# Layer 1's attention on eight cores: denominators turned to 128x8 by small transfers, product on GpSimd, scores and sums in another order

### What does this kernel compute?

```python
q = _apply_rope((x @ w_q).reshape(B, S, N_HEAD, HEAD_DIM).transpose(0, 2, 1, 3))
k = _apply_rope((x @ w_k).reshape(B, S, N_KV_HEAD, HEAD_DIM).transpose(0, 2, 1, 3))
v = (x @ w_v).reshape(B, S, N_KV_HEAD, HEAD_DIM).transpose(0, 2, 1, 3)
k = jnp.repeat(k, N_GROUP, axis=1)
v = jnp.repeat(v, N_GROUP, axis=1)
scores = jnp.einsum('bhqd,bhkd->bhqk', q, k) * scale
attn = jax.nn.softmax(scores, axis=-1)
out = jnp.einsum('bhqk,bhkd->bhqd', attn, v)
out = out.transpose(0, 2, 1, 3).reshape(B, S, D_MODEL)
return out @ w_o
```

### What does the change do?

The matrix `E2` and the `total` matmul go. A window's four rows of partial sums go through DRAM into a tile `sm` of 128x16; VectorE adds the halves and takes the reciprocal of 128x8; the result goes through DRAM and comes back spread over 64 rows for each head (`bc`); GpSimd makes the product. `pavc` and `bc` are double-buffered. TensorE's order is now by periods of three key tiles: scores of the group of one, scores of the group of two, values of three tiles; sums are held back until three quads or more are finished, or the window ends. ScalarE's program is the same but for the name of the list.

```diff
 def sp_ra(sp, K):
     B = K.ra
-    for n, (jp, v, w) in enumerate(R_WINS):
+
+    def queries(n):
+        jp, v, w = R_WINS[n]
         u = 2 * jp + v
-        if n == 0:
-            sp.dma_start(out=B.E[:], in_=K.caps["E2"][:]).then_inc(B.s_e, 16)
         if n >= 2:
             sp.wait_ge(B.s_s, r_group_of(NT * (n - 1) - 1) + 1)
         sp.dma_start(out=B.qw[n % 2][:], in_=K.qT1f[128 * u:128 * u + 128,
                                                   512 * w:512 * w + 512]).then_inc(
             B.s_lq[n % 2], 16)
 
+    def turned(n):
+        sp.wait_ge(B.s_psm, n + 1)
+        sp.dma_start(out=K.sums1[n % 2][:], in_=B.part[0:128:32, :]).then_inc(B.s_row, 16)
+        sp.wait_ge(B.s_row, 16 * (n + 1))
+        sp.dma_start(out=B.sm[:].rearrange("p (r j) -> p r j", j=4),
+                     in_=K.sums1[n % 2].rearrange("r (p j) -> p r j", j=4)).then_inc(
+            B.s_sml, 16)
+
+    def spread(n):
+        sp.wait_ge(B.s_rc, n + 1)
+        sp.dma_start(out=K.recs1[n % 2].rearrange("h (p j) -> p h j", j=4),
+                     in_=B.rc[:].rearrange("p (h j) -> p h j", j=4)).then_inc(B.s_rcs, 16)
+        if n >= 2:
+            sp.wait_ge(B.s_ao, n - 1)
+        sp.wait_ge(B.s_rcs, 16 * (n + 1))
+        for h in range(2):
+            sp.dma_start(out=B.bc[n % 2][64 * h:64 * h + 64, :],
+                         in_=K.recs1[n % 2][h:h + 1, :].to_broadcast([64, 512])).then_inc(
+                B.s_bc[n % 2], 16)
+
+    queries(0)
+    queries(1)
+    for n in range(len(R_WINS)):
+        turned(n)
+        spread(n)
+        if n + 2 < len(R_WINS):
+            queries(n + 2)
+
 
 def pe_ra(pe, K):
     B = K.ra
     A = K.a1
-    groups = r_groups()
+    periods = (len(R_GROUPS) + 1) // 2
 
     def scores(k):
-        i0, cnt = groups[k]
+        i0, cnt = R_GROUPS[k]
         if k >= 2:
             pe.wait_ge(B.s_exp, k - 1)
         for i in range(cnt):
@@ -1462,68 +1500,66 @@
                                 tile_position=(64 * ii, 0))
         ins.then_inc(B.s_s, 1)
 
-    def values(k, i, n, kt):
+    def values(i):
+        n, kt = divmod(i, NT)
         v = R_WINS[n][1]
-        pt = B.PT[k % R_NPT]
         if kt == 0 and n:
             pe.wait_ge(B.s_pav, n)
         for ii in range(2):
             gr = 2 * v + ii
-            o = 1024 * i + 512 * ii
+            k, o = r_cols(i, ii)
             ins = pe.matmul(B.PAV[64 * ii:64 * ii + 64, :],
-                            A.V[:, 256 * kt + 64 * gr:256 * kt + 64 * gr + 64], pt[:, o:o + 512],
+                            A.V[:, 256 * kt + 64 * gr:256 * kt + 64 * gr + 64],
+                            B.PT[k % R_NPT][:, o:o + 512],
                             start=(kt == 0), stop=(kt == NT - 1), tile_position=(0, 64 * ii),
                             skip_group_check=True)
         if kt == NT - 1:
             ins.then_inc(B.s_av, 1)
 
-    def sums(i):
-
-        n, kt = divmod(i, NT)
-        if kt == 0 and n:
+    def sums(q):
+        n, j = divmod(q, NT // 2)
+        if j == 0 and n:
             pe.wait_ge(B.s_psm, n)
         for r in range(4):
-            k = r_group_of(i + r // 2)
-            o = 1024 * (i + r // 2 - groups[k][0]) + 512 * (r % 2)
+            k, o = r_cols(2 * q + r // 2, r % 2)
             ins = pe.matmul(B.PSM[32 * r:32 * r + 32, :], B.ones32[:],
-                            B.PT[k % R_NPT][:, o:o + 512], start=(kt == 0), stop=(kt == NT - 2),
-                            tile_position=(0, 32 * r), skip_group_check=True)
+                            B.PT[k % R_NPT][:, o:o + 512], start=(j == 0),
+                            stop=(j == NT // 2 - 1), tile_position=(0, 32 * r),
+                            skip_group_check=True)
         ins.then_inc(B.s_sm, 1)
 
-    def total(n):
-
-        pe.wait_ge(B.s_part, n + 1)
-        pe.matmul(B.PSM[:], B.E[:], B.part[:], start=True, stop=True).then_inc(B.s_tot, 1)
-
     pe.wait_ge(B.s_c, 1)
-    pe.wait_ge(B.s_e, 16)
     scores(0)
-    scores(1)
-    for k, (i0, cnt) in enumerate(groups):
-        if k + 2 < len(groups):
-            scores(k + 2)
-        pe.wait_ge(B.s_exp, k + 1)
-        for i in range(cnt):
-            values(k, i, *divmod(i0 + i, NT))
-        for i in range(i0, i0 + cnt):
-            n, kt = divmod(i, NT)
-            if kt == 3 and n:
-                total(n - 1)
-            if kt == 7:
-                for m in range(i - 7, i, 2):
-                    sums(m)
-            elif kt % 2 == 1 and kt > 7:
-                sums(i - 1)
-    total(len(R_WINS) - 1)
+    i = 0
+    q = 0
+    for m in range(periods):
+        if 2 * m + 1 < len(R_GROUPS):
+            scores(2 * m + 1)
+        pe.wait_ge(B.s_exp, 2 * m + 1)
+        if 2 * m + 2 < len(R_GROUPS):
+            scores(2 * m + 2)
+        else:
+            pe.wait_ge(B.s_exp, len(R_GROUPS))
+        end = 3 * m + 2 if 2 * m + 2 < len(R_GROUPS) else R_KTS
+        while i < end:
+            values(i)
+            i += 1
+            if i % NT == 0:
+                while 2 * q < i:
+                    sums(q)
+                    q += 1
+        if i // 2 - q >= 3:
+            while 2 * q + 1 < i:
+                sums(q)
+                q += 1
 
 
...
 def dve_ra(v, K):
     B = K.ra
     c = K.dve
     v.memset(B.ones32[:], 1.0).then_inc(B.s_c, 1)
+    for n in range(len(R_WINS)):
+        v.wait_ge(B.s_av, n + 1)
+        if n >= 2:
+            v.wait_ge(B.s_ao, n - 1)
+        v.tensor_copy(B.pavc[n % 2][:], B.PAV[:]).then_inc(B.s_pav, 1)
+        v.wait_ge(B.s_sm, NT // 2 * (n + 1))
+        v.tensor_copy(B.part[:], B.PSM[:]).then_inc(B.s_psm, 1)
+        v.wait_ge(B.s_sml, 16 * (n + 1))
+        v.tensor_tensor(B.tot[:], B.sm[:, 0:8], B.sm[:, 8:16], OP.add).then_inc(*c.up())
+        v.wait_ge(*c.now())
+        v.reciprocal(B.rc[:], B.tot[:]).then_inc(B.s_rc, 1)
+
+
+def pool_ra(g, K):
+    B = K.ra
     for n, (jp, vv, w) in enumerate(R_WINS):
-        v.wait_ge(*c.now())
-        v.wait_ge(B.s_av, n + 1)
-        v.tensor_copy(B.pavc[:], B.PAV[:]).then_inc(B.s_pav, 1)
-        v.wait_ge(B.s_sm, NT // 2 * (n + 1))
-        v.tensor_copy(B.part[:], B.PSM[:]).then_inc(B.s_part, 1)
-        v.wait_ge(B.s_tot, n + 1)
-        v.tensor_copy(B.sums[:], B.PSM[:]).then_inc(B.s_psm, 1)
-        v.wait_ge(B.s_psm, n + 1)
-        v.reciprocal(B.recip[:], B.sums[:]).then_inc(*c.up())
-        v.wait_ge(*c.now())
-        v.tensor_tensor(K.aoT1[2 * jp + vv][:, 512 * w:512 * w + 512], B.pavc[:], B.recip[:],
-                        OP.mult).then_inc(*c.up())
+        g.wait_ge(B.s_pav, n + 1)
+        g.wait_ge(B.s_bc[n % 2], 32 * (n // 2 + 1))
+        g.tensor_tensor(K.aoT1[2 * jp + vv][:, 512 * w:512 * w + 512], B.pavc[n % 2][:],
+                        B.bc[n % 2][:], OP.mult).then_inc(B.s_ao, 1)
 
 
 
...
+    K.sums1 = [nc.dram_tensor(f"sums1_{i}", [4, 512], F32, kind="Internal").ap()
+               for i in range(2)]
+    K.recs1 = [nc.dram_tensor(f"recs1_{i}", [2, 512], F32, kind="Internal").ap()
+               for i in range(2)]
...
     B.ones32 = sc.sb("l1_ones32", [128, 32], BF16)
-    B.E = sc.sb("l1_E2", [128, 128], F32)
-    B.sums, B.pavc, B.recip, B.part = (
-        sc.sb("l1_" + nm, [128, 512], F32) for nm in ("sums", "pavc", "recip", "part"))
-    (B.s_c, B.s_e, B.s_lq, B.s_s, B.s_exp, B.s_av, B.s_sm, B.s_pav, B.s_psm, B.s_part,
-     B.s_tot) = sems(nc, "l1a", "c e lq*2 s exp av sm pav psm part tot").values()
+    B.pavc, B.bc = ([sc.sb(f"l1_{nm}{i}", [128, 512], F32) for i in range(2)]
+                    for nm in ("pavc", "bc"))
+    B.part = sc.sb("l1_part", [128, 512], F32)
+    B.sm = sc.sb("l1_sm", [128, 16], F32)
+    B.tot, B.rc = (sc.sb("l1_" + nm, [128, 8], F32) for nm in ("tot", "rc"))
+    (B.s_c, B.s_s, B.s_exp, B.s_av, B.s_sm, B.s_pav, B.s_psm, B.s_row, B.s_sml, B.s_rc, B.s_rcs,
+     B.s_ao, B.s_lq, B.s_bc) = sems(
+        nc, "l1a", "c s exp av sm pav psm row sml rc rcs ao lq*2 bc*2").values()
...
     pool_fin_weights(g, K)
+    pool_ra(g, K)
```

More of the change, by code:

```diff
@@ L1422, in r_groups, with r_cols @@
     return out
+R_GROUPS = r_groups()
 def r_group_of(i):
     return 2 * (i // 3) + (i % 3) // 2
+def r_cols(i, ii):
+    k = r_group_of(i)
+    o = 1024 * (i - R_GROUPS[k][0]) + 512 * ii
+    return k, o
 def sp_ra(sp, K):
     B = K.ra
-    for n, (jp, v, w) in enumerate(R_WINS):
+    def queries(n):
+        jp, v, w = R_WINS[n]
         u = 2 * jp + v
-        if n == 0:
-            sp.dma_start(out=B.E[:], in_=K.caps["E2"][:]).then_inc(B.s_e, 16)
         if n >= 2:
@@ L1520, in act_ra @@
 def act_ra(a, K):
     B = K.ra
-    groups = r_groups()
-    for k, (i0, cnt) in enumerate(groups):
+    for k, (i0, cnt) in enumerate(R_GROUPS):
         a.wait_ge(B.s_s, k + 1)
         if k >= R_NPT:
-            j0, jc = groups[k - R_NPT]
+            j0, jc = R_GROUPS[k - R_NPT]
             a.wait_ge(B.s_sm, (j0 + jc - 1) // 2 + 1)
@@ L1760, in _consts_host @@
     c["Eq4"] = eq4
[L1761 to L1764, removed]
     for v in range(2):
```

### What did one profiled run look like?

The page is one execution under the profiler, slowest core; times in us unless marked ns, Lnnn a source line. Parts: engine busy times, 40 slices in busy tenths (PEclk is TensorE's granted clock), DMA queues, the critical chain, the costliest instruction groups (busy, mean ns, idle before and its releaser), DMA issues.

```text
span 5080.1 us, 79400 instructions; the slowest of 8 cores (5067.3 to 5080.1 us)
## 1 busy us (share of the span) xinstructions
PE 4204.1 (83%) x28196; PEld 1373.8 (27%) x28196; DVE 1711.3 (34%) x2256; ACT 3975.9 (78%) x3302; POOL 257.5 (5%) x338
## 2 busy tenths in 40 slices
PE   6777777878778899986998978888888888888888
PEld 3311111111132333333444422222222222222223
DVE  5641212212157233357773721112121111111123
ACT  4689999999921899954222489999999999999990
POOL 0140000000000000021002300000000000000001
PEclk9956565555678999998999999999999999999999
DMA  4164000000022200045233100000000000000007
GB/s 117 38 91 52 1 1 1 1 1 1 1 85 76 51 17 26 33 149 199 103 109 113 53 22 6 5 5 5 5 5 5 5 5 5 5 5 5 6 3 265
DMA packets 92882, 213.71 MB, mean 42 GB/s; under 512 B 13401, under 2 KB 48346, under 8 KB 90846
## 3 DMA queue, kind: packets, MB, share of 16 engines
q1 hardware_dynamic: 70014, 139.95, 8.4%
q0 software_dynamic: 22496, 68.70, 5.9%
HBM read 161.15 MB, written 82.58 MB: 48 GB/s over the span
## 4 chain that ended last, share of the span: by engine, by line
ACT 41%; PE 32%; issue 17%; DVE 5%; DMA 3%; POOL 1%; ACTq 1%; DVEq 0%; POOLq 0%; SPq 0%
ACT l_PT L1528 26%; ACT l0a_PT L534 14%; PE l0f_PS L944 4%; PE l0f_PAV L958 4%; PE l_PLH L1272 3%; PE f_PP L784 3%; PE g_PK L1628 2%; PE g_PV L1655 2%; PE g_PR L1641 2%; PE l0f_PSM L972 1%; PE l_PS L1459 1%; PE l_PAV L1473 1%; PE l0a_PS L470 1%; DMA out<-fin_x 1%; DMA fin_x<-a 1%
## 5 line engine op out<-in xcount | busy, mean ns | idle before, releaser
L1528 ACT ACTIVATE l_PT<-l_PS,bound 128x2048 bf16<-128x2048 f32 x1365 | 1972.3, 1540 | 27.4 <-PE l_PS L1459 23.7
L534 ACT ACTIVATE l0a_PT<-l0a_PS,bound 128x1024 bf16<-128x1024 f32 (+4 forms) x768 | 1049.8, 1444 | 50.3 <-PE l0a_PS L470 41.8
L1459 PE MATMUL l_PS<-l_qw,l_kT 64*128 64x512 bf16 x4096 | 686.7, 383 | 333.5 <-ACT l_PT L1528 323.6
L1473 PE MATMUL l_PAV<-l_PT,l_V 128*64 128x512 bf16 x4096 | 712.1, 398 | 26.9 <-DVE l_pavc L1539 26.2
L470 PE MATMUL l0a_PS<-l0a_qT,l0a_kT 32*128 32x512 bf16 (+3 forms) x2304 | 413.0, 529 | 213.8 <-ACT l0a_PT L534 209.2
L1006 ACT ACTIVATE l0f_PT<-l0f_PS,bound 128x1536 bf16<-128x1536 f32 (+1 forms) x330 | 476.3, 1503 | 57.2 <-PE l0f_PS L944 55.8
L1539 DVE COPY l_pavc<-l_PAV 128x512 f32<-128x512 f32 x64 | 44.3, 692 | 1363.1 <-PE l_PAV L1473 1363.1
L1488 PE MATMUL l_PSM<-l_PT,l_ones 128*32 128x512 bf16 x4096 | 374.6, 388 | 0.0
L1459 PEld LDWEIGHTS l_PS<-l_qw,l_kT 64*128 64x128 bf16 x4096 | 163.9, 93 | 735.2 <-issue 735.1
L557 DVE TENSOR_TENSOR l0a_PT<-l0a_PT,l0a_tri 128x256 bf16<-128x256 bf16 x256 | 65.8, 289 | 818.6 <-ACT l0a_PT L534 815.1
L489 PE MATMUL l0a_PAV<-l0a_PT,l0a_V 128*32 128x512 bf16 (+3 forms) x2304 | 315.3, 538 | 20.3 <-DVE l0a_PT L557 18.7
(11 more groups left out here) (238 smaller groups left out, 4261.1 us busy)
## 6 DMA issues: line engine op xcount, KB each, us to landing
l0q_x<-x SPq DMA_DIRECT2D x32, 512.0 KB, 3.6
tail_x<-x SPq DMA_DIRECT2D x32, 512.0 KB, 4.6
x<-tail_x SPq DMA_DIRECT2D x32, 512.0 KB, 3.5
g_x<-x SPq DMA_DIRECT2D x32, 512.0 KB, 4.6
a<-g_x POOLq DMA_DIRECT2D x32, 512.0 KB, 3.9
fin_x<-a SPq DMA_DIRECT2D x32, 512.0 KB, 5.9
out<-fin_x POOLq DMA_DIRECT2D x32, 512.0 KB, 6.2
kT0f<-f_slk SPq DMA_DIRECT2D x64, 128.0 KB, 1.8
```

The costliest lines, as they stand in the source:

```text
L534: a.activation(cols(B.PT[k % 6], cnt, lead), cols(B.PS[k % 2], cnt, lead), AF.Exp, bias=K.a0.cb[:], scale=1.0).then_inc(B.s_exp, 1)
L1459: ins = pe.matmul(B.PS[k % 2][:, o:o + 512], A.kT[v][64 * ii:64 * ii + 64, 128 * kt:128 * kt + 128], B.qw[n % 2][64 * ii:64 * ii + 64, :], ...
L1473: ins = pe.matmul(B.PAV[64 * ii:64 * ii + 64, :], A.V[:, 256 * kt + 64 * gr:256 * kt + 64 * gr + 64], pt[:, o:o + 512], start=(kt == 0), s ...
L1528: a.activation(B.PT[k % R_NPT][:, 0:1024 * cnt], B.PS[k % 2][:, 0:1024 * cnt], AF.Exp, bias=K.a1.cb[:], scale=0.125).then_inc(B.s_exp, 1)
```

### How fast was the old version?

| what | value |
|---|---|
| time, median of 3 | 5083.64 us (5081.72 to 5083.99) |
| the profiled execution, slowest core | span 5080.1 us (all cores 5067.3 to 5080.1) |
| 1365 exponentials of this attention | 2956.0 to 4947.8 us |
| ScalarE busy in 3200 to 3600 us | 394.94 of 400 us |
| TensorE busy in the same stretch, granted clock | 328.98 us, 0.99 |
| TensorE's scores waiting for an exponential, whole attention | 323.6 us |
| a full float32 copy of 128x512 out of `PAV` (VectorE) | 692 ns |
| a GpSimd tensor_tensor, 128x512 bf16 from f32, earlier in layer 1 | 1435 ns |

### What happened to the run time?

The edit cost 1.5% of the run time.

| | before | after |
|---|---|---|
| time, median of the runs | 5083.82 us (5081.72 to 5119.82) | 5164.26 us (5158.18 to 5177.07) |
| ratio to before | 1 | 1.0147, 95% interval 1.0114 to 1.0181 |
| profiled execution, slowest core | span 5080.1 us | span 5175.4 us (cores 5141.8 to 5175.4) |
| exponentials of this attention, first to last start | 1991.8 us | 2058.3 us |
| last exponential's end to the projection's first matmul | 8.75 us | 17.6 us |

The kernel became slower by 1.5%: 0.0147 x 5084 = 75 us (interval 58 to 92; the medians themselves lie 80 us apart).

The account below looks back on a forecast made before the run. The prediction took ScalarE, busy with the exponentials, to bound the kernel. Window turns -17, batches +4 and the last chain +5 gave -8 us, so 5076 us, with a range of 5059 to 5098.

Parts of the forecast that it names:

- ScalarE bounds the kernel, and its idle time is all that can be won: In this attention, 1365 exponentials keep ScalarE busy for 1972.3 us; only its 27.4 us idle ahead of them can be won.
- Quiet periods go on lasting 2.87 us: Periods away from window ends: the change leaves the exponentials alone, so the 2.87 us seen before was taken to stay.
- The worst case that the prediction worked out: Every period with a batch of sums loses 0.07 us, 22 us in all, more than window turns give back: 5095 us.
- Batches of three quads cost 4 us: In some 320 periods with batched sum matmuls on TensorE, each loses a little over 0.01 us: 4 us lost.
- The turns of the windows give 17 us: At 64 window turns, `total` goes and about 0.15 us of waiting each stays: 27 - 10 = 17 us won.
- The last window's chain grows by 5 us: At the end, four transfers at about 2 us and a 1.4 us product replace `total`, copy, reciprocal and product: about +5 us.

### Why was the prediction wrong?

**The main cause.** After the change TensorE waits twice for the same count of exponentials ahead of the scores of each group of two. The second wait takes 0.11 us on a loop with no slack, 682 times: 0.11 x 682 = 75 us, against 75 us measured. With that one wait taken out of the changed kernel the ratio to before fell from 1.0147 to 1.0014; with it alone put into the old kernel the ratio rose to 1.0134.

**ScalarE bounds the kernel, and its idle time is all that can be won.** This step failed first. ScalarE was 99% busy, but what set the period was the loop through the one PSUM tile of the group of two: 1.969 us of exponential, 0.144 us to the scores, 0.760 us to the next exponential, together 2.873 us. ScalarE by itself, with the overlap of 0.10 us that its instructions show, needs 1.969 + 1.109 us less twice the overlap, or 2.87 us. The two limits lay within a few ns of each other, so the busy share couldn't tell that the loop held as well. From the ScalarE limit it seems that TensorE's idle 0.4 and 0.8 us per period are slack; on the loop they are none, since that idle time is the wait for the exponential itself.

**Quiet periods go on lasting 2.87 us.** This is the step that decided the result. The forecast added up the matmuls of a period and put the waits between them at nothing; the profile doesn't count wait instructions as work. The worst case that the prediction worked out, 5095 us, had batches of sums costing 22 us, and no wait. The diff shows both waits: the one in the loop and the one in `scores`. The quiet period was 2.983 us.

**Batches of three quads cost 4 us.** About right away from the turns. In such a period the scores of the group of one came 2.07 us after the pair before them, where 2.06 was forecast. With quads done as they are finished, and the doubled wait kept, the time over the median period fell by 4 to 5 us away from the turns. At the turns 8 to 12 us came on top, and the kernel was no faster (5166.8 against 5164.3 us).

**The turns of the windows give 17 us.** Not so. With the doubled wait taken out, the exponentials of this attention spanned 1990.8 to 1991.4 us on the eight cores, where the kernel before had 1989.1 to 1992.1: nothing was won. The `total` is gone, but at the turn TensorE still waits for the copy of PAV, 28.8 us over all windows against 26.2 before, and scores stand behind that wait. By the traces these are those of the group of one in all 63 turns; in the kernel before they were those of the group of one in 42 and of the group of two in 21. TensorE's timeline at a turn of the kernel with one wait:

```profile
3613.43 0.61 PE L1497 MATMUL l_PS<-l_qw,l_kT 64*128 64x512 bf16 x4 [0.41 <-ACT l_PT L1563]
3613.97 0.41 PE L1511 MATMUL l_PAV<-l_PT,l_V 128*64 128x512 bf16 x2
3614.30 0.40 PE L1525 MATMUL l_PSM<-l_PT,l_ones 128*32 128x512 bf16 x4
3615.39 0.62 PE L1511 MATMUL l_PAV<-l_PT,l_V 128*64 128x512 bf16 x4 [0.69 <-DVE l_pavc L1575]
3615.95 0.96 PE L1497 MATMUL l_PS<-l_qw,l_kT 64*128 64x512 bf16 x6
```

The sums cover a part of the copy and 0.69 us of waiting stays. The scores of the group of one start 2.52 us after the pair before them, against 1.31 us in a quiet period (3607.57 to 3608.88), and ScalarE stands still for 0.34 us. In the changed kernel itself, with its longer period, the turns hide a little more: what the periods last over the median, the batches with them, adds up to 24 us, against 31 before (on six of the eight cores; on the other two it is some 15 us more, at a granted clock of 0.79 to 0.85 from 3800 to 4100 us, where the others had 1.00). So turns and batches together gave 7 us, where 17 - 4 = 13 were forecast.

**The last window's chain grows by 5 us.** Right in direction, too small. Timeline of the kernel after, from the copy of the sums to the projection; in the kernel before, the same stretch went from 4951.28 to 4958.55 us:

```profile
5017.52 0.69 DVE L1578 COPY l_part<-l_PSM 128x512 f32<-128x512 f32 x1 [0.66 <-PE l_PSM L1525]
5018.28 0.52 SPq L1454 DMA_DIRECT2D sums<-l_part  x1
5020.03 0.36 SPq L1456 DMA_DIRECT2D l_sm<-sums  x1
5022.00 0.17 DVE L1580 TENSOR_TENSOR l_tot<-l_sm 128x8 f32<-128x8 f32 x1 [3.79 <-DMA l_sm<-sums]
5022.27 0.20 DVE L1582 RECIPROCAL l_rc<-l_tot 128x8 f32<-128x8 f32 x1
5022.55 0.36 SPq L1462 DMA_DIRECT2D recs<-l_rc  x1
5026.22 1.10 SPq L1468 DMA_DIRECT2D l_bc<-recs  x2
5029.97 1.26 POOL L1590 TENSOR_TENSOR l_aoT<-l_pavc,l_bc 128x512 bf16<-128x512 f32 x1 [32.07 <-DMA l_bc<-recs]
...
5032.20 4.18 PE L1613 MATMUL fin_PO<-fin_wo,l_aoT 128*128 128x512 bf16 x10 [14.81 <-POOLq L66]
```

From the copy to the projection it is 14.7 us, where it was 7.3: +7.4 us, and +8.9 us counted from the last exponential. The forecast had four transfers at 2 us and a product of 1.4 us in place of 5.85 us of work, which is +3.6 us; it called that about 5. The first two took 1.75 and 1.97 us to the next step, but the reciprocals' way to DRAM 3.67 us and the way back 3.75 us, 11.1 us in all; on the eight cores the four together took 9.3 to 11.8 us. From the last exponential's end to the projection it was 15.1 to 17.7 us on the eight cores, against 8.75 to 9.1 before: +6 to +9 us. In the 63 windows before it, this chain lies under the next window's work, and the exponentials of the kernel with one wait took no longer for it.

**The sum, as measured:** 682 x 0.111 = +76 us for the second wait, -7 us for turns and batches, +6 to +9 us for the last chain, together +75 to +78 us; the ratio gives 75 us with an interval of 58 to 92. The profiled execution of the kernel after lies 11 us above the median. Its slowest core had a mean granted clock of 0.81 in the projection, between the levels of 2.4 and 1.2 GHz, and took 143 us from there to the end, where six other cores took 120 to 122; so its whole span is not compared here, only its parts.

What neither kernel shows is what the transposed denominators are worth by themselves. The changed kernel with one wait is still 7 us slower than before (ratio 1.0014, interval 1.0002 to 1.0025), which the last chain's +6 to +9 us can account for; that is read from the traces and not shown by a run, as the old end chain wasn't tried in the new order.

### What carries over to other kernels?

Before costing a change, ask whether the busiest engine is paced by itself or by a loop that it is part of: add up instruction, hand-over and answer from start to start, and compare with the period. On a loop without slack, count the waits between the release and the first instruction behind it as well as the work; a wait that was already met still took 0.11 us here, so let one place own each wait. And where one engine is busy 99% in two kernels, compare the count of its instructions in equal windows, since lost overlap of neighbouring instructions doesn't show as idle time.

### What did the runs show of the hardware?

- A wait instruction on TensorE's queue whose condition is met took 0.106 us, and the first matmul behind the doubled wait came 0.106 (old order) to 0.111 us (new order) later.
- Neighbouring exponentials on ScalarE overlap by 0.10 us in the trace when the second one's input is ready in time: durations of 1.969 and 1.109 us in the kernel before, starts 2.87 us apart for the pair.
- A reciprocal of 128x8 took 0.20 us where one of 128x512 took 3.35 us, but writing the 4 KB of reciprocals to DRAM took 2.2 us to the next step (median of 64 windows on the slowest core of the changed kernel, 1.6 to 3.7), and reading them back spread over 128 partitions 3.8 us to the product (3.5 to 5.1). The median from issue to landing was 1.8 us for a transfer of 128 KB (`kT0f<-f_slk`) in the kernel before.
